# Softmax normalisation of the first attention moved from VectorE to GpSimd

## The edit

VectorE keeps the reciprocals of the sums, and waits for GpSimd before it overwrites a slot of them. GpSimd multiplies the probabilities by them, the 65 compressed columns by a tensor_tensor with a broadcast operand, the 256 local ones by a tensor_scalar. The factor 0.5 goes into VectorE's copy of the context out of PSUM. GpSimd's chain for half a head is cut into four parts (first Newton step, the other two, scaling, swapped product), one behind the normalisation of each tile.

```diff
--- before.py
+++ after.py
@@ -68,16 +68,6 @@
         link(e.tensor_tensor(a, y, y, ALU.mult))
         link(e.tensor_tensor(a, a, v, ALU.mult))
         link(e.tensor_scalar(a, a, -0.5, 1.5, ALU.mult, ALU.add))
-        link(e.tensor_tensor(y, y, a, ALU.mult))
-
-
-def rsqrt_tensor_steps(e, link, y, v, a, half, const):
-
-    link(e.tensor_tensor(half, v, const[:, 0, :], ALU.mult))
-    for _ in range(3):
-        link(e.tensor_tensor(a, y, y, ALU.mult))
-        link(e.tensor_tensor(a, a, half, ALU.mult))
-        link(e.tensor_tensor(a, a, const[:, 1, :], ALU.add))
         link(e.tensor_tensor(y, y, a, ALU.mult))
 
 
@@ -828,24 +818,22 @@
                     v.tensor_reduce(MX[:, s, 1:2], PS[:, B_S + s, 2 * P:WIDTH0], AX, ALU.max,
                                     negate=True).then_inc(maxed, 1)
 
-                def normalise(h, t):
+                def reciprocals(h, t):
                     s, u = t % 2, T * h + t
                     dve.wait_ge(expd, u + 1)
+                    ge(dve, p_ready, u - 1)
                     v.reciprocal(RS[:, s, :], LS[:, s, :]).then_inc(recip_link, 1)
-                    dve.wait_ge(recip_link, u + 1)
-                    v.tensor_scalar(PB[:, s, 0:2 * P], PB[:, s, 0:2 * P], RS[:, s, 0:1], 0.5, ALU.mult, ALU.mult)
-                    v.tensor_scalar(PB[:, s, 2 * P:WIDTH0], PB[:, s, 2 * P:WIDTH0], RS[:, s, 1:2], 0.5,
-                                    ALU.mult, ALU.mult).then_inc(p_ready, 1)
 
                 def copy_ctx(h, f):
                     dve.wait_ge(ctx_done, T * h + 4 * f + 4)
-                    v.tensor_copy(CTXT[:, h, f * 512:(f + 1) * 512], PS[:, B_CTX + f, :]).then_inc(ctx_copied, 1)
+                    v.tensor_scalar(CTXT[:, h, f * 512:(f + 1) * 512], PS[:, B_CTX + f, :], 0.5, None,
+                                    ALU.mult).then_inc(ctx_copied, 1)
 
                 def step(i, p):
                     for t in range(T):
                         h, u = lagged(i, t, LAG_SCORES + 1)
                         if real(h, H0):
-                            normalise(h, u)
+                            reciprocals(h, u)
                         if real(i, H0):
                             bias(i, p, t)
                         if t == 0 and real(i - 1, H0):
@@ -948,43 +936,72 @@
             def _(pool):
                 g = nc.gpsimd
 
-                def scale(h, p, f):
+                def scale(h, p, f, part):
                     n = 2 * h + f
-                    link = Link(pool, nrm_link, n * (RSQRT_TENSOR_STEPS + 1))
                     tt = slice(4 * f, 4 * f + 4)
-                    pool.wait_ge(summed, n + 1)
-                    r = NRM[:, 2, f, :]
-                    rsqrt_tensor_steps(g, link, r, NRM[:, 0, f, :], NRM[:, 1, f, :], NRM[:, 3, f, :], NC)
+                    v, half, a, r = NRM[:, 0, f, :], NRM[:, 1, f, :], NRM[:, 3, f, :], NRM[:, 2, f, :]
                     x = RAW[:, p, tt, 0:256].rearrange("p t (a d) -> p a t d", a=2)
-                    for a in range(2):
-                        ins = g.tensor_tensor(x[:, a], x[:, a], r.rearrange("p (a t) -> p a t", a=2)[:, a, :]
-                                              .unsqueeze(2).to_broadcast([P, 4, HD0]), ALU.mult)
-                    link(ins)
-                    ge(pool, roped, n)
-                    sw = SW[:].rearrange("p (t a d) -> p t a d", t=4, a=2)
-                    for a in range(2):
+
+                    def newton(link):
+                        link(g.tensor_tensor(a, r, r, ALU.mult))
+                        link(g.tensor_tensor(a, a, half, ALU.mult))
+                        link(g.tensor_tensor(a, a, NC[:, 1, :], ALU.add))
+                        link(g.tensor_tensor(r, r, a, ALU.mult))
+                    if part == 0:
+                        link = Link(pool, nrm_link, n * (RSQRT_TENSOR_STEPS + 1))
+                        pool.wait_ge(summed, n + 1)
+                        link(g.tensor_tensor(half, v, NC[:, 0, :], ALU.mult))
+                        newton(link)
+                    if part == 1:
+                        link = Link(pool, nrm_link, n * (RSQRT_TENSOR_STEPS + 1) + 5)
+                        newton(link)
+                        newton(link)
+                    if part == 2:
+                        link = Link(pool, nrm_link, n * (RSQRT_TENSOR_STEPS + 1) + RSQRT_TENSOR_STEPS)
                         for b in range(2):
-                            ins = g.tensor_tensor(sw[:, :, a, 32 * b:32 * b + 32],
-                                                  x[:, a, :, 32 * (1 - b):32 * (1 - b) + 32],
-                                                  S0T[:, tt, a * ROPE0 + 32 * b:a * ROPE0 + 32 * b + 32], ALU.mult)
-                    ins.then_inc(swapped, 1)
+                            ins = g.tensor_tensor(x[:, b], x[:, b], r.rearrange("p (a t) -> p a t", a=2)[:, b, :]
+                                                  .unsqueeze(2).to_broadcast([P, 4, HD0]), ALU.mult)
+                        link(ins)
+                    if part == 3:
+                        ge(pool, roped, n)
+                        sw = SW[:].rearrange("p (t a d) -> p t a d", t=4, a=2)
+                        for c in range(2):
+                            for b in range(2):
+                                ins = g.tensor_tensor(sw[:, :, c, 32 * b:32 * b + 32],
+                                                      x[:, c, :, 32 * (1 - b):32 * (1 - b) + 32],
+                                                      S0T[:, tt, c * ROPE0 + 32 * b:c * ROPE0 + 32 * b + 32], ALU.mult)
+                        ins.then_inc(swapped, 1)
+
+                def normalise(h, t):
+                    s, u = t % 2, T * h + t
+                    pool.wait_ge(recip_link, u + 1)
+                    g.tensor_tensor(PB[:, s, 2 * P:WIDTH0], PB[:, s, 2 * P:WIDTH0],
+                                    RS[:, s, 1:2].to_broadcast([P, C0 + 1]), ALU.mult)
+                    g.tensor_scalar(PB[:, s, 0:2 * P], PB[:, s, 0:2 * P], RS[:, s, 0:1], 1.0,
+                                    ALU.mult, ALU.mult).then_inc(p_ready, 1)
 
                 def sinks(h, p):
                     ge(pool, scored, T * (h - 1))
                     g.tensor_copy(CK[:, p, C0:C0 + 1], SKT[:, bass.ds(h, 1)]).then_inc(sink_k_set, 1)
 
                 def step(i, p):
-                    if real(i - 1, H0):
-                        scale(i - 1, 1 - p, 1)
-                    if real(i, H0):
-                        sinks(i, p)
-                        scale(i, p, 0)
+                    for t in range(T):
+                        if t == 0 and real(i, H0):
+                            sinks(i, p)
+                        h, u = lagged(i, t, LAG_SCORES + 1)
+                        if real(h, H0):
+                            normalise(h, u)
+                        if t < 4 and real(i - 1, H0):
+                            scale(i - 1, 1 - p, 1, t)
+                        if t >= 4 and real(i, H0):
+                            scale(i, p, 0, t - 4)
                 step(0, 0)
                 step(1, 1)
                 with pool.Fori(2, H0 - 1, 2) as i:
                     step(i, 0)
                     step(i + 1, 1)
                 step(H0, 0)
+                step(H0 + 1, 1)
```

## The computation

```python
q  = apply_rope(rmsnorm(q, qn_w), pos)                  # lk likewise, with kn_w
attn  = softmax(concat([cs, sink_s[..., None]]))        # 64 compressed entries and a sink
ctx_c = attn[..., :C] @ cv + attn[..., C:] * sink_v
lattn = softmax(where(lmask, ls, -1e9))                 # a window of 128 tokens back
ctx_l = lattn @ lv
merged = 0.5 * (ctx_c + ctx_l)
```

## The kernel as it stood

| | us |
|---|---|
| median of three runs (1709.57, 1706.76, 1707.47) | 1707.47 |
| span of the profiled execution | 1709.3 |
| TensorE busy, 550 to 700 us | 137.39 of 150 |
| VectorE busy, 550 to 700 us | 127.36 of 150 |
| ScalarE busy, 550 to 700 us | 84.92 of 150 |
| GpSimd busy, 550 to 700 us | 74.74 of 150 |
| GpSimd waiting for VectorE's square sums, 400 to 700 us | 125.6, 22 times |

### Its profile

How to read it: one execution, slowest core, us unless ns; L and a number is a source line. 1 busy time by engine, 2 the same in 40 slices (tenths; PEclk the granted TensorE clock), 3 DMA queues, 4 the chain that set the end, 5 groups by cost and what they waited for, 6 DMA issues and landing times. The chain is left out here.

```text
span 1709.3 us, 25356 instructions
## 1 busy us (share of the span) xinstructions
PE 1537.2 (90%) x7661; PEld 1094.3 (64%) x7661; DVE 1002.9 (59%) x2225; ACT 666.5 (39%) x1776; POOL 365.0 (21%) x822
## 2 busy tenths in 40 slices
PE   3589998799999999897679999999999999999979
PEld 2478887788888888786445555555555555555558
DVE  6445554788888888723175556564656556565311
ACT  2223332455555555510123443434343434434410
POOL 2041221544555554400021011010101011010000
PEclk8699999899999999998769999999999999999989
DMA  5524410010000000001000010000000000001000
GB/s 161 119 77 125 129 51 28 15 29 14 28 14 28 14 27 14 1 1 42 0 15 7 7 52 13 28 7 29 14 27 14 13 23 13 28 13 39 14 16 22
DMA packets 48342, 55.98 MB, mean 33 GB/s; under 512 B 17418, under 2 KB 42978, under 8 KB 48258
## 3 DMA queue, kind: packets, MB, share of 16 engines
q1 hardware_dynamic: 48258, 54.90, 11.5%
HBM read 53.31 MB, written 1.31 MB: 32 GB/s over the span
## 5 line engine op out<-in xcount | busy, mean ns | idle before, releaser
L1362 DVE TENSOR_REDUCE MN<-PS 128x1 f32<-128x512 f32 (+3 forms) x384 | 213.3, 557 | 265.6 <-PE PS L1261 170.5
L1473 ACT ACTIVATE PT<-PS 128x512 f32<-128x512 f32 (+3 forms) x384 | 188.4, 491 | 348.3 <-PE PS L1245 223.3
L1277 PE MATMUL PS<-PT,V 128*65 128x512 f32 (+3 forms) x768 | 302.0, 495 | 9.7 <-DVE BIG L1408 5.1
L1240 PE MATMUL PS<-QH,KHL 128*128 128x512 f32 (+3 forms) x384 | 210.5, 548 | 1.8 <-issue 1.8
L1258 PE MATMUL PS<-KH,QH 64*128 64x512 f32 (+3 forms) x384 | 173.3, 454 | 2.3 <-DVE MN L1362 1.5
L1277 PEld LDWEIGHTS PS<-PT,V 128*65 128x65 f32 x768 | 86.2, 139 | 78.0 <-issue 45.1
L1242 PE MATMUL PS<-QL,KH 65*128 65x512 f32 (+3 forms) x384 | 133.7, 348 | 0.0
L905 ACT ACTIVATE PB<-PS,MX 128x256 f32<-128x256 f32 x128 | 60.9, 476 | 182.9 <-DVE MX L828 182.9
L1548 POOL TENSOR_TENSOR TMP<-RAW,T 128x160 f32<-128x160 f32 x128 | 67.8, 551 | 294.5 <-DVE RAW L1374 215.2
L1258 PEld LDWEIGHTS PS<-KH,QH 64*128 64x128 f32 x384 | 72.9, 190 | 66.3 <-issue 25.4
L1290 PE MATMUL PS<-WR,XNT 128*128 128x384 f32 x256 | 97.8, 509 | 9.6 <-POOL BR L1538 5.3
(11 more groups left out here) (228 smaller groups left out, 3502.8 us busy)
## 6 DMA issues: line engine op xcount, KB each, us to landing
WR<-in_w SPq DMA_DIRECT2D x24, 384.0 KB, 3.4
ROWS<-reciprocals SPq DMA_DIRECT2D x32, 256.0 KB, 3.5
BIG<-routing_weights SPq DMA_DIRECT2D x16, 384.0 KB, 5.4
BR<-in_b SPq DMA_DIRECT2D x24, 192.0 KB, 3.3
BIG<-routing_weights SPq DMA_DIRECT2D x16, 256.0 KB, 4.8
BIG<-in_gate_t SPq DMA_DIRECT2D x8, 384.0 KB, 5.5
BIG<-in_up_t SPq DMA_DIRECT2D x8, 384.0 KB, 6.1
BIG<-in_down_t SPq DMA_DIRECT2D x8, 384.0 KB, 6.6
```

The source lines that it names most:

```text
L1240: nc.tensor.matmul(bank, KHL[:, p, j * P:(j + 1) * P], QH[:, hh, first:first + w], start=True, stop=False)
L1277: ins = nc.tensor.matmul(PS[0:HD1 + 1, B_O, first - half * 512:512], V1[:, p, j, :], PT[:, at:at + w], start=(j == 0), stop=end)
L1362: v.tensor_reduce(dst, PS[:, B_M + c % 2, 0:w], AX, ALU.max, negate=True).then_inc(m_reduced, 1)
L1473: nc.scalar.activation(PT[:, at:at + w], PS[:, B_ST + c % 3, 0:w], ACT.Exp).then_inc(expd, 1)
```

## A guess before measuring

The loop over VectorE and GpSimd in the first attention was taken to bound the kernel: net about +0.6 us per half head, some 30 halves, +18 us, giving 1725 us, 8 times in 10 between 1698 and 1750.

## On the chip

The kernel now needs 2.4% more time.

The changed kernel takes 1748.12 us (median of four runs, 1746.94 to 1752.19), against 1707.71 us for the kernel before in the same comparison: a ratio of 1.0239, interval 1.0223 to 1.0254. It is 40.4 us slower. The spans of the two profiled executions, 1746.2 and 1709.3 us, differ by 36.9.

The account below looks back on a forecast made before the run.

Parts of the forecast that it names:

- the loop: First attention, each half head: VectorE from rotation to square sums, then GpSimd's chain, 7.5 us, until the next rotation.
- its slack: Between the end of GpSimd's chain and VectorE's next rotation: 1.7 us, which three normalisations, 2.4 to 3.0 us, would use up.
- The size of one normalisation: One tile on GpSimd: 0.3 us for 65 columns plus 0.5 to 0.7 for 256, together 0.8 to 1.0 us.
- GpSimd gets 0.4 us back: GpSimd's two scaling operations, averaging 1.22 us, would run faster without VectorE's normalisation beside them: some 0.4 us back.
- The sum: Three normalisations less slack, 0.7 to 1.3 us, less 0.4 back: net about +0.6 us per half head.
- VectorE's part of the loop: From VectorE's rotation to its release of GpSimd by maxima and square sums: 4.0 us, with no growth counted.
- only expected to wait: TensorE in the first attention would wait longer at each rotation; no size of its own was given.
- The way to the other side: Normalisation under 0.7 us, loop keeps slack, VectorE's rotation tile 0.5 us shorter: 15 us less, 1692 us; faster by over 0.2%: 0.24.

## Afterwards

### Why the prediction had the direction right and the size wrong

**The main cause.** The changed kernel takes 1748.12 us against 1707.71, because GpSimd now does three tiles' normalisations between VectorE's square sums and VectorE's next rotation, and these two engines form a loop that each half head (four of eight tiles) runs through once. With the normalisation on GpSimd for those three tiles of four alone, the kernel took 1734.93 us (before, on that chip: 1709.71); with it on GpSimd for the fourth tile alone, which stands outside the loop, 1705.21 us; with it all back on VectorE and the rest of the change kept, 1710.29 us. From the first rotation to the last the traces take 454.4 us with the change and 419.1 before: these 35.3 us are nearly all of the 36.9 by which the two profiled spans differ.

**That the loop would eat its slack and then set the pace: right for most halves.** The slack was put at 1.7 us. In a half read from the trace after, the rotation starts 0.03 us behind the end of GpSimd's chain, where it started 1.73 us behind it. In one half of six it doesn't hold, as said below.

**The size of one normalisation, 0.8 to 1.0 us: right, at the low end.** It takes 0.87 us from the work before to the work behind it, of which 0.08 was there already as the gap between two steps of the chain: each adds 0.79. The 65 columns take 0.29 us, and 256 columns of tensor_scalar 0.48 undisturbed, just under the estimate of 0.5 to 0.7. The Trainium skill, GPSIMD Engine Reference, section Engine selection, calls GpSimd about half as fast as VectorE on two-input work and roughly at line rate with one input. The trace agrees roughly for this one-input operation: 0.48 us on GpSimd and 0.36 on VectorE for the same 256 columns.

**That GpSimd gets 0.4 us back because VectorE's normalisation goes: wrong in its reason, and nothing came back in sum.** The two scaling operations did get faster, from 1.22 to 1.04 us each, 0.36 in all. But what had slowed them was VectorE's subtraction for the next weights, and not its normalisation. Before, one pair of scalings in two took 2.75 us in place of 2.04, and in that pair the subtraction ran; the pair beside which a normalisation ran took 2.04. The change keeps the subtraction and moves GpSimd's chain against it. It now meets a Newton step (one of the short operations on 8 columns): once a head an operation of 0.20 us takes 0.92, from 585.86 to 586.78, while the subtraction runs from 585.77 to 586.72. That is 0.72 us per head, 0.36 per half, on the loop, and the gain is gone. The collision moved; it didn't go away. The Trainium skill, SBUF — State Buffer, section Who interferes with whom, says that a VectorE instruction with two SBUF inputs contends with a GpSimd instruction that reads SBUF, and that the port pair they share is locked exclusively. The trace agrees for this subtraction: the GpSimd operation ends 0.06 us after it.

The sum hid this miss. Three normalisations at 0.79 add 2.4 us to GpSimd's chain with nothing back, where 2.7 less 0.4 had been forecast, 2.3. That the chain's growth came out right is luck.

**What the sum left out: the steps that made the size wrong.** VectorE's part of the loop was taken as unchanged at 4.0 us. In the mean of twelve halves it became 4.28, because the fourth normalisation runs beside the rotation (1.47 us for it, and 0.85 for an addition that took 0.69) or beside the last two small operations of the square sums. With three tiles of four on GpSimd and the fourth on VectorE it was 4.03; with the fourth alone on GpSimd, 4.30. And TensorE, which was only expected to wait, slowed the loop in turn. The fourth tile's normalisation is queued behind GpSimd's copy of the sink column, which waits up to 3.5 us for scores; TensorE waits for it (1.12 us, close behind a wait of 1.27 for the rotation), its granted clock falls to 0.50, and the next rotation starts 1.65 us behind the end of GpSimd's chain. One interval in six lasts 15.8 to 16.0 us for this. How much of that delay is the clock's and how much the waits' isn't told apart by any run.

Per half head, in means of twelve halves of each trace:

| us | before | after | change | forecast |
|---|---|---|---|---|
| VectorE's part | 4.02 | 4.28 | +0.26 | 0 |
| GpSimd's chain | 7.86 | 10.19 | +2.33 | +2.3 |
| slack behind it | 1.75 | 0.32 | -1.43 | -1.7 |
| interval | 13.63 | 14.79 | +1.16 | +0.6 |

So the 0.56 us that were missing are VectorE's part and the slack that the late halves leave unused. With the sink copy moved behind that wait the late intervals were gone, the slack was 0.04 and the interval 0.22 us shorter in the trace; the time, 1752.05 us, didn't show it. Over 31 intervals 1.16 us make 36, where 18 had been forecast.

**The way to the other side** (the loop keeps its slack, VectorE's tile with the rotation is shorter by 0.5 us, 15 us less) was tried in effect with only the fourth tile on GpSimd. The loop kept its slack, the interval fell by 0.15 us and not by 0.5, and the time by 0.26% (0.12 to 0.39%). Relief of VectorE in that tile brought little; its part of the loop was even longer, 4.30 us against 4.02, as the work on GpSimd runs beside it.

### What to carry to other kernels

Before work is moved to an idle engine, find the loop that runs through it: an engine at half load can still stand between two handovers whose slack is 1.7 us, and what is queued between them on an engine that goes through its list in order adds to the loop (here 0.79 us for each of three normalisations). Price the loop by the time from handover to handover, not by busy shares, and put the moved work where the engine waits for its next release: one tile in four outside the loop cost nothing, the other three cost 25 us. Before a collision's cost is booked as a gain, look in the trace which instruction stands beside the slow one in the slow case and not in the fast one: here it was one that the change kept, and the cost came back elsewhere.

### What the runs showed of the hardware that was not expected

- TensorE's granted clock was 0.50 for 6.8 us (596.90 to 603.70 of the changed kernel's trace); it fell in the second of two waits, of 1.27 and 1.12 us with 1.2 us of work between them. Matmuls of 128x384 took 0.52 us in place of 0.34.
- A GpSimd operation on 8 columns took 0.92 us in place of 0.20 beside a VectorE subtraction of two SBUF tensors, and one on 256 columns 1.47 in place of 0.48 beside the rotation's product. Of these two the shorter is the worse hit in proportion.
- A stretch of some 20 us at a lower granted clock (0.67, then 0.50) in the second attention of the trace of the kernel whose sink copy stands later, in code that no run changed; what set it off isn't known.
